# Running-maximum scans, their differences and their exponentials moved from the bisection to behind it

### What is the reference?

```python
# RWKV branch, per channel, along t
k = k * tmk + x_prev * (1 - tmk); v = ...; r = sigmoid(...)
p = max(w + bb, k_t)                     # running maximum
bb = p + log(exp(w + bb - p) + exp(k_t - p) + 1e-8)
# the state aa follows with the same maximum and exponentials
# expert branch
Sm = softmax(xn @ Wr + br)               # tokens x 8 experts
G, idx = top_k(Sm.T, n_tok // 8)         # each expert's tokens
mid = silu(tokens @ W_up + b_up); out = mid @ W_down + b_down
y[idx] += G * out
x = x + rwkv(xn) + y
```

### Which lines change?

The scans and the differences leave the bisection, steps and loop alike. Three of the scans take the places of `exp_sum` 0 to 2 between the index steps, and the rest, with the differences and all the `exp_sum`s, go into VectorE's list of stages. ScalarE's `abexp` leaves the loop of the projections and stands, for all four pairs, behind the sigmoids of r and ahead of `ORDER`. The first column of `st` is set to 1 just ahead of the `exp_sum`s of each pair, where it was set once for all.

```diff
@@ -553,12 +553,14 @@
                         h_token_major(b + 2)
                         x_channel_major(b + 2)
                         h_channel_major(b + 2)
-                abexp(i)
 
 
             act.wait_ge(r_ready, B)
             for i in range(PAIRS):
                 a.activation(rb[:, 2 * i:2 * i + 2, :], rb[:, 2 * i:2 * i + 2, :], ACT.Sigmoid)
+
+            for i in range(PAIRS):
+                abexp(i)
 
             def ln(i):
 
@@ -812,7 +814,6 @@
                 exponent_step(3 * b + 1)
                 mix_v(b, b)
                 exponent_step(3 * b + 2)
-                running_max(b)
                 if b == 0:
                     exponent_step(3)
 
@@ -822,7 +823,6 @@
             link(v.tensor_scalar(delta[:, :], cand[:, :], 0.5, None, ALU.mult))
             link(v.tensor_scalar(cand[:, :], cand[:, :], 1.5, None, ALU.mult))
             reach()
-            below_max(0)
             mantissa_step(0)
 
 
@@ -834,9 +834,7 @@
                     mantissa_step(i * TURN_STEPS + (3 * s + 1 - TURN_STEPS))
                     mix_v(b, s)
                     mantissa_step(i * TURN_STEPS + (3 * s + 2 - TURN_STEPS))
-                    running_max(b)
                     mantissa_step(i * TURN_STEPS + (3 * s + 3 - TURN_STEPS))
-                below_max(i)
                 mantissa_step(i * TURN_STEPS)
             turned(2 * TURN_STEPS, PAIRS - 1)
 
@@ -847,6 +845,8 @@
 
 
             def exp_sum(b):
+                if b % 2 == 0:
+                    link(v.memset(st[:, b:b + 2, 0:1], 1.0))
                 dve.wait_ge(abexp_ready, b // 2 + 1)
                 v.tensor_tensor_scan(st[:, b, 1:T + 1], ca[:, b, :], cb[:, b, :], 1.0, ALU.mult, ALU.add)\
                     .then_inc(s_ready, 1)
@@ -855,7 +855,6 @@
                 v.tensor_scalar(gt[:, :], pE[:, :], cand[:, 0:1], 0.0, ALU.is_gt, ALU.add, accum_out=gtc[:, 0:1])
                 v.tensor_scalar(eq[:, :], pE[:, :], cand[:, 0:1], 0.0, ALU.is_equal, ALU.add, accum_out=eqc[:, 0:1])\
                     .then_inc(ties_ready, 1)
-            link(v.memset(st[:, :, 0:1], 1.0))
             dve.wait_ge(ties_ready, 1)
             link(v.tensor_tensor_scan(rank[:, :], onesw[:, :], eq[:, :], 0.0, ALU.mult, ALU.add))
             dve.wait_ge(ties_psum, 1)
@@ -866,12 +865,12 @@
             link(v.tensor_tensor(gt[:, :], gt[:, :], eq[:, :], ALU.add))
             link(v.tensor_tensor_scan(rank[:, :], onesw[:, :], gt[:, :], 0.0, ALU.mult, ALU.add))
             v.tensor_copy(selc[:, :], rank[:, W - 1:W]).then_inc(selc_ready, 1)
-            exp_sum(0)
+            running_max(0)
             dve.wait_ge(selc_psum, 1)
             link(v.tensor_copy(need[:, :], sel_ps[:, 2:3]))
 
             v.scalar_tensor_tensor(eq[:, :], rank[:, :], need[:, 0:1], gt[:, :], ALU.add, ALU.mult).then_inc(slot_ready, 1)
-            exp_sum(1)
+            running_max(1)
             dve.wait_ge(slot_psum, 1)
             for half in range(2):
                 of_half = sl_ps[:, 0:2 * P].rearrange("p (l c e) -> p l c e", l=2, e=E)[:, :, :, EH * half:EH * half + EH]
@@ -919,7 +918,7 @@
             one_hot_lo(0)
             one_hot_hi(1)
             own_expert(0)
-            exp_sum(2)
+            running_max(2)
             indices(0)
             one_hot_lo(1)
             def above_state(i):
@@ -1003,8 +1002,11 @@
                 v.tensor_tensor(st[:, b, 0:T], st[:, b, 0:T], xT[:, b, 1:T + 1], ALU.add).then_inc(x2_ready, 1)
 
 
-            for stage, n in [(exp_sum, 3), (own_expert, 1), (above_state, 0), (indices, 1), (exp_sum, 4), (exp_sum, 5),
-                             (exp_sum, 6), (above_state, 1), (exp_sum, 7), (above_state, 2), (recurrence, 0), (attended, 0),
+            for stage, n in [(running_max, 3), (own_expert, 1), (below_max, 0), (indices, 1), (below_max, 1),
+                             (running_max, 4), (running_max, 5), (below_max, 2), (exp_sum, 0), (exp_sum, 1),
+                             (running_max, 6), (running_max, 7), (below_max, 3), (exp_sum, 2), (exp_sum, 3),
+                             (above_state, 0), (exp_sum, 4), (exp_sum, 5), (above_state, 1), (exp_sum, 6), (exp_sum, 7),
+                             (above_state, 2), (recurrence, 0), (attended, 0),
                              (recurrence, 1), (attended, 1), (above_state, 3), (normalise_x1, 0), (normalise_x1, 1),
                              (hidden, 0), (receptance, 0), (recurrence, 2), (attended, 2), (recurrence, 3),
                              (attended, 3), (receptance, 1), (hidden, 1), (hidden, 2), (x2, 0), (normalise_x1, 2),
```

### What does the profiler show before the change?

The page is one execution under the profiler, slowest core; times in us unless marked ns, Lnnn a source line. Parts: engine busy times, 40 slices in busy tenths (PEclk is TensorE's granted clock), DMA queues, the critical chain, the costliest instruction groups (busy, mean ns, idle before and its releaser), DMA issues.

```text
span 276.6 us, 2953 instructions
## 1 busy us (share of the span) xinstructions
PE 189.2 (68%) x781; PEld 112.4 (41%) x781; DVE 212.8 (77%) x620; ACT 177.9 (64%) x284; POOL 149.2 (54%) x146
## 2 busy tenths in 40 slices
PE   2995867776700143654893859993799999999910
PEld 2872423323200042512671726653347475444410
DVE  3956899999999999699999953999379797757220
ACT  2362649686708900587798299985299899996210
POOL 8135996414130004778687878888865826300730
PEclk9997995997975555555899599998699999999985
DMA  6801469830000000111132324122323314430690
GB/s 177 233 0 56 115 152 238 261 153 0 0 0 0 2 0 11 40 30 40 40 31 40 39 50 41 41 22 38 39 30 28 28 9 39 40 38 0 76 142 9
DMA packets 28532, 16.12 MB, mean 58 GB/s; under 512 B 7446, under 2 KB 27718, under 8 KB 28486
## 3 DMA queue, kind: packets, MB, share of 16 engines
q0 software_dynamic: 9856, 6.43, 18.3%
q1 hardware_dynamic: 18230, 9.51, 12.3%
q10 hardware_dynamic: 432, 0.01, 0.1%
HBM read 9.52 MB, written 8.52 MB: 65 GB/s over the span
## 4 chain that ended last, share of the span: by engine, by line
PE 32%; DVE 23%; POOL 16%; issue 12%; ACT 9%; DMA 2%; DVEq 1%; ACTq 0%
POOL out L460 10%; PE mv_ps L1209 7%; POOL gath L452 5%; PE mm L1199 4%; PE mm L1038 3%; DVE cand L783 3%; PE mv_ps L1133 3%; PE moe L1177 2%; DVE st L851 2%; PE moe L1168 2%; DVE xtok L900 2%; PE small L1199 2%; DVE st L790 2%; DVE hit L766 2%; DMA brow<-in_br 2%
## 5 line engine op out<-in xcount | busy, mean ns | idle before, releaser
L460 POOL DMA_INDIRECT out<-xtok,idx x32 | 54.0, 1689 | 20.9 <-issue 8.5
L452 POOL DMA_INDIRECT gath<-xn_rows,idx x32 | 40.9, 1279 | 38.1 <-DVE idx L914 28.1
L1168 PE MATMUL moe<-xtok,wup 128*128 128x512 f32 (+1 forms) x48 | 27.8, 693 | 11.1 <-ACT htok L595 6.0
L1209 PE MATMUL mv_ps<-vb,wcp 128*128 128x512 f32 x64 | 28.8, 592 | 0.0
L993 DVE TENSOR_TENSOR vb<-mm,kd 128x512 f32<-128x512 f32 x22 | 15.1, 689 | 15.5 <-PE mm L1199 15.2
L1177 PE MATMUL moe<-wdn,htok 128*128 128x128 f32 (+1 forms) x192 | 26.2, 299 | 0.0
L1177 PEld LDWEIGHTS moe<-wdn,htok 128*128 128x128 f32 (+1 forms) x192 | 25.4, 214 | 1.7 <-issue 1.0
L428 POOL TENSOR_TENSOR rb<-rb,gath 128x512 f32<-128x512 f32 x8 | 11.6, 1454 | 22.0 <-ACT rb L527 21.7
L486 POOL DMA_DIRECT2D out<-ca x8 | 10.3, 1488 | 23.1 <-ACT ca L647 20.9
L420 POOL TENSOR_SCALAR htok<-xtok,negm,rs 128x128 f32<-128x128 f32 x32 | 14.8, 485 | 12.9 <-DVE nb L730 8.3
L1199 PE MATMUL mm<-rb,wcm 128*128 128x512 f32 x44 | 21.2, 592 | 0.0
(11 more groups left out here) (192 smaller groups left out, 495.1 us busy)
## 6 DMA issues: line engine op xcount, KB each, us to landing
xtok<-in_x SPq DMA_DIRECT2D x8, 256.0 KB, 5.3
xn_rows<-htok SPq DMA_DIRECT2D x4, 512.0 KB, 3.4
out<-ca POOLq DMA_DIRECT2D x8, 256.0 KB, 4.8
wdn<-in_W_down SPq DMA_DIRECT2D x2, 512.0 KB
wup<-in_W_up SPq DMA_DIRECT2D x1, 682.0 KB
gath<-xn_rows,idx POOLq DMA_INDIRECT x32, 2.5
out<-xtok,idx POOLq DMA_INDIRECT x32, 3.3
wdn<-in_W_down SPq DMA_DIRECT2D x1, 340.0 KB
```

What stands on the lines that cost most here:

```text
L452: g.indirect_dma_start(out=gath[:, e, k, :], out_offset=None, in_=xn_rows[:, :], in_offset=bass.IndirectOffsetOnAxis(ap=idx[:, e * NG + k: ...
L460: g.indirect_dma_start(out=out_rows, out_offset=bass.IndirectOffsetOnAxis(ap=idx[:, e * NG + k:e * NG + k + 1], axis=0), in_=yo[:, s, k, : ...
L1168: t.matmul(moe[j % 2][0:fj, :], wup[:, e // EG, P * j:P * j + fj], xg[:, e % 2, :], start=True, stop=True).then_inc(up_psum, 1)
L1209: last = t.matmul(mv_ps[:, :], wcp[:, j, :], rel[:, b % 2, j, :], start=(j == 0), stop=(j == NJ - 1))
```

### How fast was the old version?

| what | value |
|---|---|
| median of 3 runs (range) | 279.01 us (276.77 to 279.16) |
| profiled execution: its time, its span | 278.5 us, 276.6 us |
| busy share PE / VectorE / ScalarE / GpSimd | 68% / 77% / 64% / 54% |
| the chain that ended last: PE / VectorE / GpSimd / issue / ScalarE | 32% / 23% / 16% / 12% / 9% |
| of it, GpSimd's scatters (L460) and gathers (L452) | 10% and 5% |

### What was predicted before the run?

VectorE was taken to bound the kernel; first difference done at 106.6 us, ScalarE's line 19.6 us, logarithm 1.1, then 14.2 put the first SiLU at 140 to 141 us, 12 to 13 later, unabsorbed: 291 us, range 285 to 295.

### Faster or slower?

The edit cost 3.9% of the run time.

The changed kernel took 288.56 us (288.16 to 289.29), against 277.89 us before on the same chip: a ratio of 1.0391, with a 95% interval of 1.0317 to 1.0466. It is 10.7 us slower.

The account below looks back on a forecast made before the run.

Parts of the forecast that it names:

- The bisection's gain: Twelve VectorE operations removed from the bisection at up to 0.8 us each: 9.7 us at most, taken as 8 us.
- an empty step: Bisection step with no scan or difference in it: 1.21 us, of which VectorE idles about 0.4 us.
- The 0.8 us that an operation adds to a step: In the bisection, a scan or difference of 1.22 us overfills VectorE's gap, lengthening a step from 1.21 to 2.02 us.
- ScalarE's line of four pairs and two table loads: ScalarE's exponentials ahead of the first logarithm, startable only behind the first difference: 19.6 us, from 106.6 to 126 us.
- the 14.2 us: Stretch after the first logarithm up to the first SiLU, taken as the same sequence as before from 113.31 to 127.55 us.
- ScalarE's part: All four pairs' passes, 17 us, now ahead of the first logarithm in ScalarE's order; called worse than VectorE's 6 us.
- VectorE's work alone: The twelve operations put back behind the bisection, about 14 us with almost no idle time to fill: 6 us slower.
- The way to a time that is not slower: Bisection gives back all 9.7 us; GpSimd and ScalarE's later slack absorb the late first scatter: 277 us; within 1% 0.05, faster 0.04.

### Why was the prediction right, and which of its terms were off?

The main cause: eight scans and four differences, twelve operations of VectorE, and ScalarE's exponentials that depend on them were taken from a stretch in which they cost 9.2 us together, and put into a stretch that the whole rest of the kernel waits for, where they cost 20.3 us. From the end of the bisection to the first SiLU it took 42.2 us before (85.36 to 127.55) and 62.5 us after (76.20 to 138.74). The difference of 11.2 us stands at the first SiLU, 10.9 us of it at GpSimd's first scatter (136.83 to 147.69), and 10.9 us in the span. The measured 10.7 us (277.89 to 288.56) are that.

- The prediction said slower, 291 us within 285 to 295; 288.56 us was measured. Its mechanism held: the end of the bisection moves forward, ScalarE's line of four pairs begins only at the first difference, and the delay goes through the first SiLU and the scatters to the end without being absorbed.
- The bisection's gain was put at 8 us: 9.7 us as the most that the twelve operations could give, less something for steps that TensorE would then hold. It was 9.16 us, but the number came near in part by luck, as it has two parts. With the twelve operations left out alone the bisection ended 6.4 us earlier, less than 8. With ScalarE's exponentials moved alone, for which the prediction put nothing, it ended 2.06 us earlier, and with both out 9.05 us. The reason for the deduction held: VectorE's waits for the matmul that sums the count grew from 2.6 us in all before to 6.3 us after. The exponentials in the loop added to them at one step at least: with the operations out and the exponentials still in, a step took 3.76 us, because TensorE's transposes ahead of the count's matmul waited 2.08 us for ScalarE. The 2.06 us were mostly something else, three moves of the candidate that in the kernel before had taken 0.67 to 0.99 us each instead of 0.22 us, up to the end of one of GpSimd's products.
- The prediction read about 0.4 us of idle time of VectorE in an empty step; its rows give about 0.3 us. The 0.8 us that an operation adds to a step is the difference of two measured steps (2.02 and 1.21 us) and stands.
- ScalarE's line of four pairs and two table loads was put at 19.6 us and took 19.15 us. It began at 105.47 us, as the bisection had gained more, and not at 106.6 us. For the way from the end of the first logarithm to the first SiLU the prediction took the 14.2 us that lie between 113.31 and 127.55 us before; it took 12.94 us (125.80 to 138.74). It was not the same sequence: before, the chain ran mostly over VectorE there, up to 123.2 us, and after, from 128.51 us on, over ScalarE alone. The prediction's own terms add up to 141.3 us for the SiLU, a little more than the 140 to 141 us that it wrote; it came at 138.74 us. All three misses (0.5, 1.1 and 1.3 us) put the SiLU too late. Of the 2.4 us by which the time was overestimated, 1.1 us is another thing: the kernel before took 279.01 us when the forecast was made and 277.89 us beside the changed kernel.
- The prediction called ScalarE's part the worse one, and VectorE's work alone 6 us. That ranking is not shown. With half of ScalarE's passes left out the first SiLU came 4.4 us earlier than in the changed kernel (134.33 us) and 6.8 us later than before; the kernel took 284.0 us, 4.5 us more than the 279.47 us of the kernel before beside it, and the last pair waited 3.89 us for its difference. With two of the differences earlier the kernel took 286.85 us, and ScalarE's line opened up, held by the differences that were left. So the two lines, 12.7 us of VectorE's work up to the end of the last difference and 19.15 us of ScalarE's, run side by side, and shortening one alone soon meets the other. What would be left with no ScalarE work at all was not run.
- That the place of the exponentials in ScalarE's order costs by itself is ruled out: moved alone, with the scans and differences left in the bisection, the same line ended at 99.7 us, well ahead of the second logarithm at 108.62 us, and the kernel took 276.97 us against 278.32 us. It is the lateness of the differences that turns the line into a wait.
- That the wait reaches the experts lies in ScalarE's fixed list, which the prediction took as given. The first expert's tokens were transposed by 107.42 us, 9.2 us earlier than before, but ScalarE's copy of them and the SiLU stand behind the exponentials and the first logarithms, and ScalarE was busy for 32.6 of the 34.4 us from 104.3 to 138.7 us. So the copy came at 132.03 us instead of 120.21 us. A list with the copy and the SiLU further ahead was not run; how much of the loss it would save is open.
- The way to a time that is not slower, slack of ScalarE and GpSimd behind the first scatter, did not open. GpSimd was ready earlier than before: it stood idle for 23.66 us ahead of its first scatter until ScalarE's output came, where it had been 1.78 us.

### What carries over to other kernels?

Work that fills the gaps of an interlocked loop costs only what it overhangs them (0.8 us of 1.22 us in the steps read here), so taking it out gives back less than its busy time, and where it is put it can cost its full length, with everything that depends on it. Before moving it, follow its consumers: a line of another engine that hid behind the loop (17 us of exponentials here) comes to light if its first input arrives late. Follow also what stands behind that line in the engine's fixed list, as it waits even if it needs none of it: the first expert's copy came 11.8 us later here, though its tokens were ready 9.2 us earlier. And look at long blocks on other engines inside the loop: ScalarE's exponentials held it through TensorE's transposes in one kernel, and moving only that block out was the one part of this change that may have paid (0.5%, with an interval from 0.1% to 1.0%).

### What did the runs show of the hardware that was not expected?

The table load for the exponentials stood on the path: it ran from 107.68 us, behind the two Relu passes of the first pair, although ScalarE had been idle for 28.61 us ahead of them. In the kernel in which the exponential was the first function behind the difference, the load ran at 75.43 us, in the idle stretch, and cost nothing. The Trainium skill, ScalarE: Activation LUTs, says in its section Table sets: the hidden batching unit that cheap functions such as relu are in every set. That agrees with a Relu that asked for no load, and with the load standing ahead of the first exponential alone. The Trainium skill, ScalarE: Activation LUTs, gives in its section What ACT_TABLE_LOAD costs a load of about 1283 ns and a drain of about 1380 ns, 2.66 us for a switch. The load measured 1.28 us here, but from the end of the Relu (107.66 us) to the start of the exponential (108.97 us) only 1.31 us passed, so this trace shows no drain on top, and the measurement decides.

A tiny operation of VectorE, the move of the candidate, took 0.22 us as a rule (220 ns in the median of 22 after), but 0.65 to 1.06 us in six of these 22. Each of the six ended 0.01 to 0.02 us behind the end of a product on GpSimd (`rb<-rb,gath`): the longest ran from 54.05 to 55.10 us, and the product from 53.82 to 55.08 us. The scans had left the bisection by then, so no length of a neighbouring scan explains them. By the traces VectorE's operation waited for GpSimd's to end; no run isolates this.
